# Three of sixteen u B products per chunk on GpSimd, earlier weight loads, and a new order

### What is the reference?

```python
def reference(x, ...):                       # x: 64 images of 3 x 224 x 224
    h = _L0_tok_ref(x, L0_tok_W)             # patches of 16 x 16 -> 196 tokens of 192
    h = h + _L0_attn_ref(_layernorm(h), ...) # linear attention with one fast weight matrix per head
    h = h + _L0_ffn_ref(_layernorm(h), ...)  # 192 -> 768, gelu, -> 192
    h = h + _L1_attn_ref(_layernorm(h), ...) # the mixer below
    h = h + _L1_ffn_ref(_layernorm(h), ...)  # quantized 192 -> 2 x 512, silu gate, -> 192
    return h

def _L1_attn_ref(input_states, ...):         # I = 384 channels, N = 16 states, S = 196 steps
    hidden, gate = jnp.split(proj.transpose(0, 2, 1), 2, axis=1)
    h = silu(causal depthwise conv of 4 taps(hidden) + conv_b)
    ts, Bm, Cm = jnp.split(jnp.einsum('bis,ei->bse', h, x_proj_w), [R, R + N], axis=-1)
    dt = jax.nn.softplus(jnp.einsum('bsr,ir->bsi', ts, dt_proj_w) + dt_proj_b)
    A = -jnp.exp(A_log)
    dA = jnp.exp(A[None, :, None, :] * dt[:, :, :, None])
    dBu = dt[:, :, :, None] * Bm[:, None, :, :] * h[:, :, :, None]

    def step(state, xs):
        dA_t, dBu_t, C_t = xs
        state = dA_t * state + dBu_t
        y = jnp.einsum('bin,bn->bi', state, C_t)
        return (state, y)
    ...
    y = (y + h * D[None, :, None]) * silu(gate)
    return jnp.einsum('bsi,di->bsd', y, out_proj_w)
```

### What was edited?

For states 3, 9 and 14 of each chunk the product u B is made by GpSimd (`pdbu`) and no longer by VectorE. GpSimd reads u from an SBUF buffer `us`, which it fills itself once for each chunk (`upool`); VectorE still writes u to PSUM for the other 13. The mixer's weights and the quantized layer's are issued after the second part's patches and no longer after the fourth's, in a section that now comes ahead of the third part's patches; the small mixer vectors and the decay tables are issued from ScalarE's queue at the start. All places of the list are new.

```diff
+POOLED = (3, 9, 14)
...
+def product(i):
+    return "pdbu" if i % N in POOLED else "dbu"
+
+
+def u_emptied_by(s, c):
+    return [("dbu", last_unit(s, c))]
...
-    steps = [("u", s, c)]
+    steps = [("u", s, c), ("upool", s, c)]
...
-        steps += [("exp", i), ("dbu", i), ("scan", i)]
+        steps += [("exp", i), (product(i), i), ("scan", i)]
...
 AT = dict(
-    ...    # every list of places, 0 to 2112
+    ...    # every list of places anew, 0 to 2124
...
-                use((name, *key), UBANK, [("dbu", last_unit(*key))])
+                use((name, *key), UBANK, u_emptied_by(*key))
...
-        SSM_WORDS = 2 * IC * WIDE + 3 * IC * WIDE + WIDE + 2 * N * WIDE + STBUF * SLOT + UNITS * GB
+        SSM_WORDS = 2 * IC * WIDE + 3 * IC * WIDE + 2 * WIDE + 2 * N * WIDE + STBUF * SLOT + UNITS * GB
...
+        us = cs(128, [WIDE])
...
                     if (g, p) == (0, 1):
                         load(begun[2], [(wfi[0:DH], ffn_in[0:DH]), (wfi[DH:DH + 1], ffn_in[DH:DH + 1]), (wfo[:], ffn_out)])
-                    elif (g, p) == (0, 3):
-                        load(begun[3], [(winp[:], w_inp), (cw[:], conv_w), (wxp[:, :, 0:R], w_xp[:, :, 0:R]), (wxp[:, :, BROW:PROWS], w_xp[:, :, R:]), (wdt[0:R, :], w_dt)])
-                        load(begun[3], [(wdt[R:R + 1, c * 128:(c + 1) * 128], b_dt[:, c:c + 1].rearrange("p c -> c p")) for c in range(IC)], allow_slow_non_contiguous=True)
-                        load(begun[3], [(cvec[:, i, :], v) for i, v in ((0, conv_b), (2, d_skip), (3, alpha), (4, fgate))])
-                        load(rates_loaded, [(rlog, a_log), (rpick, pick_c[R:R + N, 0]), (rgath, gather_c)])
+                        load(begun[3], [(winp[:], w_inp), (wxp[:, :, 0:R], w_xp[:, :, 0:R]), (wxp[:, :, BROW:PROWS], w_xp[:, :, R:]), (wdt[0:R, :], w_dt)])
                         load(begun[4], [(qraw, q_in), (qraw2, q_out), (identb[:], identb_c), (gin[:], g_in.partition_broadcast(TT)), (gout[:], g_out.partition_broadcast(TT)),
                                         (wop[:], w_op)])
...
                         if s == 0:
                             sp.wait_ge(*done("qw", 1, 2))
+                            sp.wait_ge(*done("m", J - 2))
+                            sp.wait_ge(*done("arow", J * NR - 1))
+                            sp.wait_ge(*done("brow", J * NR - 1))
                     if s:
-                        sp.wait_ge(*done("cmul" if which else "dbu", last_unit(s - 1, IC - 1) - N + ROWS * (q + 1)))
+                        for i in range(last_unit(s - 1, IC - 1) - N + ROWS * q + 1, last_unit(s - 1, IC - 1) - N + ROWS * (q + 1) + 1):
+                            sp.wait_ge(*done("cmul" if which else product(i), i))
...
         def _(act):
             for dst, src in ((mask[:], mask_c), (decp[:], decp_c)):
                 act.dma_start(dst, src).then_inc(begun[2], 16)
+            act.wait_ge(begun[0], W_X0)
+            for dst, src in ((cw[:], conv_w), *((cvec[:, i, :], v) for i, v in ((0, conv_b), (2, d_skip), (3, alpha), (4, fgate)))):
+                act.dma_start(dst, src).then_inc(begun[3], 16)
+            for c in range(IC):
+                act.dma_start(wdt[R:R + 1, c * 128:(c + 1) * 128], b_dt[:, c:c + 1].rearrange("p c -> c p"), allow_slow_non_contiguous=True).then_inc(begun[3], 16)
+            for dst, src in ((rlog, a_log), (rpick, pick_c[R:R + N, 0]), (rgath, gather_c)):
+                act.dma_start(dst, src).then_inc(rates_loaded, 16)
...
                         act.wait_ge(*done("u", s - 1, c))
+                        act.wait_ge(*done("upool", s - 1, c))
...
-                    dve.wait_ge(*done("dbu", i))
+                    dve.wait_ge(*done(product(i), i))
...
+                elif name == "upool":
+
+                    s, c = key
+                    pool.wait_ge(*done("dtlast" if s % 2 else "soft", s, c))
+                    pool.wait_ge(*done("silu", s, c))
+                    if s or c:
+                        pool.wait_ge(*done("pdbu", first_unit(s, c) - N + POOLED[-1]))
+                    pool.tensor_tensor(us[:, 0:width(s)], dt[:, c, 0:width(s)], hh[:, s % 2, c, 0:width(s)], ALU.mult).then_inc(sems[name], 1)
+                elif name == "pdbu":
+
+                    i, = key
+                    s, c, n = unit(i)
+                    pool.wait_ge(*done("upool", s, c))
+                    if c == 0:
+                        pool.wait_ge(*row_ready(s, 0, n))
+                    if i >= STBUF:
+                        pool.wait_ge(*done("ssum", i - STBUF))
+                    pool.tensor_tensor(carried(st[:, i % STBUF, :], s)[:, :, 1:], images(us, s), images(bc[:, 0, n, :], s), ALU.mult).then_inc(sems[name], 1)
```

More of the change, by code:

```diff
@@ L186 @@
-    mixer1=[435, 443, 464, 468, 441, 452, 506, 512, 469, 475, 515, 521, 542, 554, 557, 581, 586, 593, 590, 609, 618, 621, 736, 746],
-    rows1=[575, 606, 612, 641, 643, 678, 695, 723],
-    gate1=[630, 635, 664, 673, 747, 812],
-    scan10=[696, 698, 713, 716, 705, 722, 726, 765, 699, 715, 725, 707, 728, 733, 774, 709, 729, 727, 718, 731, 738, 776, 732, 730, 720, 737, 741, 781, 748, 734, 743, 752, 758, 783, 749, 751, 756, 764, 767, 786, 771, 757, 769, 773, 775, 809, 778, 760, 777, 780, 784, 814, 787, 772, 782, 792, 795, 816, 789, 791, 785, 797, 803, 820, 790, 796, 788, 800, 806, 829, 801, 798, 794, 805, 808, 833, 819, 802, 815, 826, 832, 842, 822, 807, 818, 831, 837, 844, 823, 810, 824, 834, 841, 848, 828, 838, 840, 849, 854, 863, 870, 1290, 1302],
@@ L190 @@
-    scan11=[843, 835, 850, 845, 853, 861, 883, 855, 851, 846, 858, 869, 886, 857, 856, 864, 872, 876, 891, 859, 860, 866, 873, 879, 896, 862, 868, 878, 882, 888, 899, 871, 874, 880, 885, 893, 904, 889, 881, 890, 897, 903, 910, 895, 887, 894, 900, 908, 913, 898, 892, 906, 912, 917, 922, 901, 902, 909, 915, 921, 925, 905, 907, 919, 924, 929, 934, 911, 916, 923, 927, 933, 937, 914, 920, 931, 936, 941, 944, 918, 928, 935, 942, 947, 950, 926, 932, 939, 948, 953, 956, 930, 940, 945, 954, 959, 963, 987, 1294, 1306],
@@ L191 @@
-    scan12=[951, 938, 946, 957, 967, 971, 989, 943, 952, 960, 973, 977, 992, 949, 958, 962, 975, 979, 994, 955, 972, 964, 978, 981, 999, 961, 982, 983, 988, 991, 1002, 966, 990, 986, 998, 1004, 1021, 996, 997, 993, 1001, 1009, 1036, 1003, 1000, 995, 1007, 1014, 1039, 1010, 1006, 1012, 1020, 1024, 1061, 1013, 1011, 1016, 1023, 1031, 1064, 1017, 1015, 1019, 1028, 1034, 1068, 1029, 1025, 1035, 1038, 1044, 1072, 1040, 1030, 1042, 1052, 1056, 1076, 1043, 1033, 1048, 1054, 1059, 1081, 1065, 1045, 1066, 1067, 1073, 1088, 1070, 1055, 1071, 1077, 1085, 1092, 1098, 1299, 1307],
@@ L192 @@
-    mixer2=[852, 865, 965, 969, 867, 877, 970, 976, 875, 884, 980, 985, 1008, 1022, 1027, 1102, 1105, 1128, 1172, 1223, 1235],
-    rows2=[1046, 1047, 1049, 1050, 1051, 1053, 1075, 1090],
-    gate2=[984, 1297, 1282, 1304, 1377, 1390],
-    scan20=[1108, 1058, 1078, 1111, 1109, 1125, 1127, 1130, 1132, 1084, 1079, 1116, 1110, 1126, 1137, 1140, 1147, 1086, 1082, 1120, 1113, 1131, 1138, 1145, 1153, 1094, 1129, 1114, 1135, 1143, 1151, 1157, 1095, 1134, 1117, 1141, 1148, 1155, 1168, 1099, 1139, 1121, 1146, 1158, 1161, 1174, 1144, 1152, 1156, 1164, 1167, 1184, 1149, 1154, 1162, 1170, 1173, 1190, 1159, 1163, 1169, 1178, 1181, 1205, 1166, 1165, 1175, 1188, 1191, 1208, 1171, 1177, 1182, 1192, 1197, 1214, 1180, 1179, 1187, 1196, 1203, 1218, 1189, 1199, 1204, 1209, 1217, 1226, 1193, 1201, 1206, 1219, 1222, 1238, 1198, 1212, 1215, 1233, 1236, 1241, 1210, 1213, 1224, 1234, 1239, 1264, 1280, 1372],
@@ L196 @@
-    scan21=[1221, 1216, 1227, 1231, 1242, 1246, 1291, 1225, 1228, 1237, 1243, 1249, 1295, 1232, 1230, 1240, 1259, 1261, 1301, 1244, 1247, 1256, 1265, 1270, 1303, 1254, 1248, 1263, 1271, 1275, 1312, 1260, 1272, 1277, 1281, 1285, 1315, 1266, 1298, 1300, 1308, 1314, 1342, 1273, 1305, 1313, 1317, 1325, 1345, 1283, 1310, 1316, 1324, 1331, 1352, 1309, 1323, 1330, 1334, 1339, 1355, 1319, 1327, 1337, 1341, 1346, 1360, 1326, 1332, 1351, 1357, 1363, 1371, 1335, 1356, 1361, 1365, 1368, 1374, 1343, 1359, 1373, 1376, 1380, 1382, 1358, 1369, 1379, 1383, 1385, 1392, 1366, 1375, 1381, 1387, 1391, 1395, 1398, 1404],
@@ L197 @@
-    scan22=[1386, 1378, 1393, 1396, 1399, 1401, 1405, 1384, 1394, 1406, 1411, 1413, 1419, 1388, 1402, 1410, 1415, 1417, 1422, 1400, 1403, 1424, 1428, 1430, 1433, 1412, 1414, 1427, 1439, 1446, 1453, 1416, 1418, 1431, 1441, 1450, 1457, 1429, 1421, 1437, 1443, 1456, 1460, 1444, 1423, 1455, 1461, 1465, 1478, 1463, 1435, 1479, 1487, 1490, 1494, 1476, 1438, 1484, 1488, 1493, 1499, 1480, 1458, 1486, 1495, 1498, 1504, 1489, 1464, 1497, 1503, 1509, 1515, 1496, 1469, 1501, 1507, 1513, 1520, 1500, 1491, 1506, 1531, 1535, 1538, 1505, 1512, 1518, 1532, 1537, 1545, 1510, 1517, 1526, 1533, 1543, 1554, 1568, 1573],
@@ L202 @@
```

(44 more changed lines are left out.)

28 lines of the change are left out of this document (removed).

### What did one profiled run look like?

One profiled execution on the slowest core, in us unless ns is written; L12 is line 12 of the kernel. 1 busy time (PEld: TensorE's weight loads), 2 busy tenths in 40 slices (PEclk: granted clock), 3 DMA queues, 4 the chain that ended last, 5 costly groups with the idle time before them and its releaser, 6 DMA issues. The chain is left out here.

```text
span 566.7 us, 6815 instructions; the slowest of 8 cores (558.0 to 566.7 us)
## 1 busy us (share of the span) xinstructions
PE 450.0 (79%) x1941; PEld 306.3 (54%) x1941; DVE 428.0 (76%) x843; ACT 359.1 (63%) x732; POOL 288.6 (51%) x449
## 2 busy tenths in 40 slices
PE   2996399999897789989769899889768776783474
PEld 2985298958663545765346555555224432452243
DVE  0333163354989999879999699989898999977884
ACT  0232214368877778999686799768977953552452
POOL 0100022101656466755636275956577676777883
PEclk9998599999999799999979979959797985596555
DMA  8806303006930017400003940000451000000001
GB/s 201 244 0 128 91 1 98 0 1 176 281 142 1 1 52 194 138 10 1 1 0 92 242 191 1 1 2 4 149 170 70 2 0 0 2 13 12 18 6 39
DMA packets 18120, 39.30 MB, mean 69 GB/s; under 512 B 3633, under 2 KB 13521, under 8 KB 17986
## 3 DMA queue, kind: packets, MB, share of 16 engines
q1 hardware_dynamic: 17826, 38.76, 23.5%
q10 hardware_dynamic: 256, 0.10, 0.1%
HBM read 37.45 MB, written 1.40 MB: 69 GB/s over the span
## 5 line engine op out<-in xcount | busy, mean ns | idle before, releaser
L1233 POOL TENSOR_TENSOR ssm_mem<-ssm_mem 128x448 f32<-128x448 f32 (+1 forms) x192 | 179.4, 952 | 101.7 <-DVE ssm_mem L1096 51.7
L688 PE MATMUL bank<-ssm_mem,ident 128*128 128x448 f32 (+1 forms) x384 | 173.7, 577 | 34.8 <-POOL ssm_mem L1233 30.6
L1096 DVE TENSOR_TENSOR_SCAN ssm_mem<-bank,ssm_mem 128x452 f32<-128x452 f32 (+1 forms) x192 | 179.0, 967 | 7.1 <-ACT bank L865 4.5
L688 PEld LDWEIGHTS bank<-ssm_mem,ident 128*128 128x128 f32 x384 | 74.1, 213 | 110.7 <-POOL ssm_mem L1233 74.7
L865 ACT ACTIVATE bank<-ssm_mem,amat 128x448 f32<-128x448 f32 (+1 forms) x192 | 109.4, 581 | 15.4 <-DVE ssm_mem L1096 12.6
L1084 DVE TENSOR_TENSOR ssm_mem<-bank,ssm_mem 128x448 f32<-128x448 f32 (+1 forms) x192 | 99.8, 553 | 9.4 <-PE bank L688 8.9
L865 ACT ACT_TABLE_LOAD x38 | 48.8, 1283 | 1.0 <-DVE bank L1073 0.3
L1196 POOL TENSOR_TENSOR small<-small,nhalf 112x2 f32<-112x2 f32 (+1 forms) x24 | 17.9, 746 | 51.8 <-DVE small L1016 51.7
L661 PE MATMUL bank<-xT,winp 96*128 96x448 f32 (+1 forms) x96 | 38.3, 534 | 5.3 <-ACT xT L799 3.0
L1211 POOL TENSOR_TENSOR h<-h,xln 112x384 f32<-112x384 f32 (+1 forms) x8 | 7.2, 895 | 64.4 <-DVE xln L1042 64.4
L805 ACT ACTIVATE xln<-h,small 112x192 f32<-112x192 f32 x42 | 21.0, 540 | 27.3 <-POOL small L1197 27.0
(11 more groups left out here) (151 smaller groups left out, 703.4 us busy)
## 6 DMA issues: line engine op xcount, KB each, us to landing
ssm_mem<-rows_scratch SPq DMA_DIRECT2D x16, 896.0 KB, 18.4
ssm_mem<-rows_scratch SPq DMA_DIRECT2D x16, 672.0 KB, 4.4
front_mem<-in_xt SPq DMA_DIRECT2D x6, 672.0 KB, 8.1
out_tiles<-h SPq DMA_DIRECT2D x6, 168.0 KB, 2.1
ssm_mem<-in_q_in SPq DMA_DIRECT2D x1, 768.0 KB, 7.4
front_mem<-in_xt SPq DMA_DIRECT2D x2, 336.0 KB, 7.1
ssm_mem<-in_x0t SPq DMA_DIRECT2D x1, 588.0 KB, 6.6
wtok<-in_w_tok SPq DMA_DIRECT2D x1, 576.0 KB, 7.3
```

Source lines behind the costliest of these rows:

```text
L688: pe.matmul(images(bank[:, YBANK, :], s), ident[:], carried(st[:, i % STBUF, :], s)[:, :, 1:], start=n == 0, stop=n == N - 1).then_inc(sem ...
L1096: dve.tensor_tensor_scan(st[:, i % STBUF, 0:n], bank[:, i % RATES, 0:n], st[:, i % STBUF, 0:n], 0.0, ALU.mult, ALU.add).then_inc(sems[name ...
L1233: pool.tensor_tensor(part, part, images(bc[:, 1, n, :], s), ALU.mult).then_inc(sems[name], 1)
```

### How fast was the old version?

| | before |
| --- | --- |
| three runs, median (lowest to highest) | 565.32 us (563.87 to 582.07) |
| the profiled execution's own time | 568.63 us |
| its span | 566.7 us on the slowest core (558.0 to 566.7 us over the cores) |
| PE / PEld busy | 450.0 us (79%) / 306.3 us (54%) |
| DVE busy | 428.0 us (76%) |
| ACT busy | 359.1 us (63%) |
| POOL busy | 288.6 us (51%) |

### What was expected?

VectorE was taken to set the pace in the stretch of all scans. The sum 565.3 - 19.9 (products) + 4.5 (late GpSimd products) - 4 (tail) = 545.9 became 547 us for possible losses elsewhere; range 533 to 564 us.

### What happened to the run time?

The kernel now needs 8.6% less time.

The changed kernel takes 515.23 us (median of 4 runs, 513.44 to 517.57); the kernel before, on the same chip, 564.6 us. The ratio is 0.9139, 95% interval 0.9086 to 0.9192: 8.6% faster. In the first batch of experiments some cores ran about 20 us longer at a lower granted clock in many runs of most kernels, the kernel before among them, so there I give no ratio and use the runs or cores without this, called undisturbed.

The account below looks back on a forecast made before the run.

Parts of the forecast that it names:

- VectorE sets the pace between the scans: Stretch with all 192 scans, 140 to 497 us: VectorE is the limit, busy 329.5 of 357 us, GpSimd only 223.8.
- The 19.9 us of products come off almost one for one: Between the scans: 36 of VectorE's 192 products removed, 0.553 us each, shorten the span by nearly their 19.9 us.
- GpSimd's late products cost 3 to 6 us: Between the scans: products queued behind a late multiply on in-order GpSimd keep scans waiting, charged at 3 to 6 us.
- The way to the other side that I named: Between the scans: GpSimd at 80% delays each scan, VectorE's freed time turns idle, about 568 us; no separate chance given.
- The new order's tail is worth 3 to 5 us, partly the same gain as the products: Last 70 us: last-layer work drawn ahead of the final scan gains 3 to 5 us, fitting into the 19.9 us freed.
- The first 140 us are held by TensorE, and the loads are plus or minus 3 us: Front before the scans: TensorE, 111.9 us busy, and loads hold it; earlier mixer and quantizer loads change plus or minus 3 us.

### Why was the prediction wrong?

The kernel went from 564.6 to 515.2 us, 49 us down; I had forecast 547 us with a range of 533 to 564. The direction and the limiting engine were right, the size and the reasons were not. The main cause is the new order of the steps, about 31 us, and next to it the earlier weight loads, 17 us: the median span of the undisturbed cores is 560.8 us before, 544.0 with the loads alone, 512.6 with loads and order and the products still on VectorE. The three products moved to GpSimd, which carried nearly my whole sum, bring 1.6 us in the new order, where the runs with and without them overlap, and in the old order no gain. What put the time below the range is VectorE's idle time, for which I had no term, and the loads, which I had put at plus or minus 3 us. That the kernel did get faster by more than 2% was luck as far as my sum goes.

- **VectorE sets the pace between the scans.** Right. It is busy 340.7 of 345.4 us there now. Shortening only its twelve instructions that make u (dt times h, once for each chunk and stage) by 12.0 us in all took 9.5 us off the kernel.
- **The 19.9 us of products come off almost one for one.** This step failed. With the products put back on VectorE in the changed kernel it took 516.8 us against 515.2; moved alone, in the old order, they gave 569.3 us. The count and the duration were good: the group shrank by 18.3 us. But in the new order VectorE gets more than half back, because its u, which reads two SBUF operands, stands while GpSimd works (0.68 to 1.55 us, 10.6 us in all), and so do some instructions that go from SBUF to SBUF: two groups of them take 15.4 us, and 10.1 with the products back on VectorE. With u reading one SBUF operand (and the factor dt left out) the same kernel takes 505.7 us. In the old order the saving turned into idle time: 37.7 us between the scans instead of 27.5, of which 7.3 us were waits for GpSimd's products.
- **GpSimd's late products cost 3 to 6 us.** Half right. In the new order VectorE shows no wait for them at all; with the 78 steps of the tail held back it is 3.8 us, in the old order 7.3 us. GpSimd's added work was 48.7 us, near the 45.7 that I had counted. The way to the other side that I named, 568 us with GpSimd's products late, is about what the products alone do in the old order (569.3 us).
- **The new order's tail is worth 3 to 5 us, partly the same gain as the products.** Drawing work forward paid, but 7.8 us and not 3 to 5: with 78 steps held back behind the last scan the kernel took 523.0 us. The tail became 24 us shorter, but the drawn-forward work took most of that back between the scans. That it needed the time freed by the products was wrong: with them back on VectorE the tail is 46.0 us too.
- **The term that I left out.** I took VectorE at 329.5 of 357 us as full, and gave the remaining 27.5 us of idle time no chance to go. With order and loads new and the products still on VectorE it idles 5.1 us between the scans, and 24.6 with the loads alone. That filled hole and the tail together make most of the order's 31 us. Part of the hole was filled by the work drawn forward from the tail: with the 78 steps held back VectorE idles 12.9 us there, in the changed kernel 4.7. Which of the order's other moves filled the rest was not tried and stays open. What the traces show is that VectorE's waits for TensorE's sums (8.9 us before, 0.8 with order and loads new) and GpSimd's for ScalarE's carry copies (48.0 us before, 24.5 in the changed kernel) went down.
- **The first 140 us are held by TensorE, and the loads are plus or minus 3 us.** Failed, by about 14 us. TensorE was busy 111.9 of 140 us, and I did not ask about the other 28. One wait held most of it: ScalarE, in order, stood 15.8 us for the quantizer's weights, and TensorE 15.2 us behind it, with a granted clock of 0.83 from 40 to 60 us and 0.74 from 60 to 80 us. With the loads alone the first scan came at 121.6 instead of 139.8 us, and the undisturbed cores took 541 to 549 us. Putting the loads back into the changed kernel cost 16.5 us.

### What carries over to other kernels?

Work moved off the busiest engine is not a saving until one has read what the receiving engine does to that engine's other instructions: here those that read two SBUF operands, or went from SBUF to SBUF, got longer, so compare the mean of each group before and after. A stage whose limiting engine is 92% busy can still have most of the other 8% to give, and an order can give it (27.5 us of idle time became 4.7 here), so count idle time as a term. In a front that an engine holds "80%", ask first for the longest single wait of any in-order queue ahead of it.

### What did the runs show of the hardware?

A VectorE product with two SBUF inputs can stand through several GpSimd instructions in a row. This is the longest u of the changed kernel (VectorE's product of dt and h), VectorE's timeline and then GpSimd's (start us, us):

```profile
371.03 1.09 DVE L1114 TENSOR_TENSOR_SCAN ssm_mem<-bank,ssm_mem 128x452 f32<-128x452 f32 x1
372.03 4.32 DVE L1082 TENSOR_TENSOR bank<-ssm_mem 128x336 f32<-128x336 f32 x1
376.27 2.08 DVE L1114 TENSOR_TENSOR_SCAN ssm_mem<-bank,ssm_mem 128x452 f32<-128x452 f32 x2
```

```profile
371.83 0.27 POOL L1294 TENSOR_SCALAR small_b<-small_b,wsc 112x1 f32<-112x1 f32 x1
372.06 1.05 POOL L1269 TENSOR_TENSOR ssm_mem<-ssm_mem 128x448 f32<-128x448 f32 x1
373.06 0.90 POOL L1248 TENSOR_TENSOR ssm_mem<-ssm_mem 128x336 f32<-128x336 f32 x1
373.92 2.06 POOL L1269 TENSOR_TENSOR ssm_mem<-ssm_mem 128x448 f32<-128x448 f32 x2
377.74 1.05 POOL L1269 TENSOR_TENSOR ssm_mem<-ssm_mem 128x448 f32<-128x448 f32 x1 [1.76 <-ACT ssm_mem L889]
```

The shortest of the same form took 0.50 us. Here it begins while a small GpSimd instruction runs and ends at 376.35 us, 0.37 us after GpSimd's next four have ended (375.98), at the first gap. The scans and the products with u from PSUM read one SBUF operand each, and kept their durations (960 and 544 ns at the mean, 967 and 553 before). The Trainium skill, page "SBUF — State Buffer", section "Who interferes with whom", says that a VectorE instruction with two SBUF inputs contends with a GpSimd instruction that reads SBUF. The same page's section "Summary: rules for kernel authors" says that the second of the two to issue blocks until the first finishes. The contention agrees with this case (u at 1.55 us, and at 0.56 us once it read one SBUF operand). The length does not: u stood through four further instructions and not only the one that it found running, and the measurement decides.

VectorE's instructions from SBUF to SBUF that write bf16 got longer as well, from 594 to 903 ns and from 619 to 1026 ns in their two groups. With the products back on VectorE and the same order and loads they took 501 and 757 ns. The section "Who interferes with whom" names `tensor_scalar`, which both groups are, among those that can take the pair of ports that VectorE and GpSimd share; the trace agrees in direction, but no run here changes these instructions alone.

After TensorE had stood 15 us in the kernel before, up to 66.5 us, its first transposes took 0.37 us each, up to 70.3 us, instead of the 0.25 us that they took before the wait, and the granted clock from 60 to 80 us was 0.74, so part of it was spent at the lower of the clock's two levels, 1.2 GHz. With the wait gone the clock was 1.00 over the whole front. One transpose before the wait and one after it:

```profile
48.02 0.25 PE L548 MATMUL bank<-ident,ssm_mem 96*112 96x96 f32 x1
...
69.13 0.37 PE L547 MATMUL bank<-ident,front_mem 96*112 96x96 f32 x1
```
